# Cross attention: values times probabilities as pairs of 64-row matmuls into two PSUM banks

**Trace summary.** One profiled execution on the slowest core, in us unless ns is written; L12 is line 12 of the kernel. 1 busy time (PEld: TensorE's weight loads), 2 busy tenths in 40 slices (PEclk: granted clock), 3 DMA queues, 4 the chain that ended last, 5 costly groups with the idle time before them and its releaser, 6 DMA issues.

```text
span 853.1 us, 14312 instructions
## 1 busy us (share of the span) xinstructions
PE 749.6 (88%) x5024; PEld 618.8 (73%) x5024; DVE 687.9 (81%) x1115; ACT 375.6 (44%) x998; POOL 460.3 (54%) x422
## 2 busy tenths in 40 slices
PE   5769897667689999999999999999989998999693
PEld 5648795556577787878778787877878787787571
DVE  6797898896987869687786968778696877869897
ACT  4577695544335234343523434352343434334332
POOL 4863555653657356354735635473564547354245
PEclk9889999789989999999999999999999999999886
DMA  8000000004030201201020120102012010000002
GB/s 303 2 0 2 1 1 13 19 19 151 10 136 4 73 2 49 74 0 49 0 74 0 49 74 0 49 0 74 0 49 74 0 49 6 7 0 25 1 3 96
DMA packets 9518, 32.80 MB, mean 38 GB/s; under 512 B 1296, under 2 KB 1424, under 8 KB 7056
## 3 DMA queue, kind: packets, MB, share of 16 engines
q1 hardware_dynamic: 9104, 31.37, 10.4%
q0 software_dynamic: 384, 1.05, 0.4%
HBM read 30.32 MB, written 2.10 MB: 38 GB/s over the span
## 4 chain that ended last, share of the span: by engine, by line
PE 55%; DVE 28%; issue 14%; DMA 1%; POOL 1%; ACT 0%; DVEq 0%; SPq 0%; POOLq 0%
PE bank L324 16%; PE bank L326 15%; PE bank L325 15%; PE bank L520 5%; DVE rope_s_sb L1252 4%; DVE rope_s_sb L1251 4%; DVE pT2l_sb L1386 1%; DVE mx_sb L1294 1%; DVE pT1l_sb L1326 1%; DVE rot_sb L1248 1%; DVE stat_sb L1159 1%; DVE xn_sb L1168 1%; DMA wq_raw_sb<-wq 1%; DVE vdl_sb L1262 1%; PE bank L439 1%
## 5 line engine op out<-in xcount | busy, mean ns | idle before, releaser
L324 PE MATMUL bank<-xTh_sb,wqh_sb 128*128 128x512 f32 (+1 forms) x320 | 123.3, 385 | 2.8 <-DVE rope_s_sb L1252 2.5
L325 PE MATMUL bank<-xTl_sb,wqh_sb 128*128 128x512 f32 (+1 forms) x320 | 121.2, 379 | 0.0
L326 PE MATMUL bank<-xTh_sb,wql_sb 128*128 128x512 f32 (+1 forms) x320 | 121.1, 379 | 0.0
L324 PE MATMUL bank<-woh_sb,o2h_sb 128*128 128x512 f32 x256 | 103.7, 405 | 2.6 <-DVE o2l_sb L1268 2.6
L325 PE MATMUL bank<-wol_sb,o2h_sb 128*128 128x512 f32 x256 | 101.4, 396 | 0.0
L326 PE MATMUL bank<-woh_sb,o2l_sb 128*128 128x512 f32 x256 | 101.2, 395 | 0.0
L651 ACT ACTIVATE q2h_sb<-rot_sb 128x512 bf16<-128x512 f32 x64 | 40.4, 631 | 137.3 <-DVE rot_sb L1255 137.3
L1255 DVE TENSOR_TENSOR rot_sb<-rot_sb,rope_s_sb 128x512 f32<-128x512 f32 x80 | 85.6, 1070 | 3.4
L1075 POOL TENSOR_TENSOR s_sb<-s_sb,rs_sb 128x512 f32<-128x512 f32 x30 | 30.7, 1046 | 94.0 <-DVE rs_sb L1382 94.0
L943 POOL TENSOR_TENSOR wol_sb<-wo_raw_sb,woh_sb 128x512 fp32r<-128x512 f32 x36 | 46.2, 1319 | 53.9 <-ACT woh_sb L651 53.9
L324 PEld LDWEIGHTS bank<-xTh_sb,wqh_sb 128*128 128x128 f32 x320 | 61.8, 193 | 14.7 <-DVE rope_s_sb L1252 2.2
(11 more groups left out here) (219 smaller groups left out, 2420.3 us busy)
## 6 DMA issues: line engine op xcount, KB each, us to landing
wq_raw_sb<-wq SPq DMA_DIRECT2D x9, 1024.0 KB, 7.4
wo_raw_sb<-wo SPq DMA_DIRECT2D x8, 1024.0 KB, 4.8
wv_raw_sb<-wv SPq DMA_DIRECT2D x9, 256.0 KB, 2.7
wk_raw_sb<-wk SPq DMA_DIRECT2D x9, 256.0 KB, 3.4
x_sb<-x SPq DMA_DIRECT2D x8, 256.0 KB, 7.2
wq_raw_sb<-ctxT SPq DMA_DIRECT2D x2, 1024.0 KB, 5.1
out<-x_sb SPq DMA_DIRECT2D x8, 256.0 KB, 2.0
s_sb<-mask SPq DMA_DIRECT2D x4, 128.0 KB, 4.7
```

Source lines behind the costliest of these rows:

```text
L324: nc.tensor.matmul(o, lhs[0], rhs[0], start=first, stop=False)
L325: nc.tensor.matmul(o, lhs[0], rhs[1], start=False, stop=False)
L326: return nc.tensor.matmul(o, lhs[1], rhs[0], start=False, stop=last)
```

**Timings so far.**

| | before |
|---|---|
| time, median of 3 | 854.26 us |
| time of the profiled execution, its span | 853.1 us |
| PE busy | 749.6 us (88%) |
| DVE busy | 687.9 us (81%) |
| POOL busy | 460.3 us (54%) |
| ACT busy | 375.6 us (44%) |
| cross-attention steps, 170 to 790 us: PE, DVE busy | 578.04, 494.73 us of 620 |
| granted PE clock there | 0.97 |

**Computes.**

```python
k = jnp.repeat(k, GROUPS, axis=1)
v = jnp.repeat(v, GROUPS, axis=1)
scores = jnp.einsum('bhqd,bhkd->bhqk', q, k) / jnp.sqrt(jnp.float32(D))
scores = jnp.where(mask == 0, jnp.float32(-1000000000.0), scores)
attn = jax.nn.softmax(scores, axis=-1)
x = jnp.einsum('bhqk,bhkd->bhqd', attn, v)
x = x.transpose(0, 2, 1, 3).reshape(nb, q_len, H * D)
return x @ Wo
```

**Modification.** The two batches of a pair are multiplied by matmuls of 64 rows each, one from partitions 0 to 63 and one from 64 to 127, in turn, into bank 0 and bank 1 of one PSUM tensor. The values have no zero blocks any more. Two pairs of batches fill both banks; they are read by one ACT and one DVE instruction of 1024 elements a partition, where two of 512 were. So there are two such hand-overs per step instead of four, and the second half of `attend2` stands as one piece ahead of output projection 1. The values themselves are written by one ACT and one DVE instruction of 128 partitions, not two of 64. The score tiles s2 share their memory with the first output tile.

```diff
-NO = 4
+NO, NOU = 4, 2
...
-            v2 = [sb(late, f"v2{h}", [P, HB // 2, 2, P], F32R) for h in "hl"]
-            s2 = [sb(late, f"s2_{c}", [P, 2, 4, T]) for c in range(2)]
+            v2 = [sb(late, f"v2{h}", [P, HB // 2, P], F32R) for h in "hl"]
+            with ExitStack() as scores:
+                s2 = [sb(scores, f"s2_{c}", [P, 2, 4, T]) for c in range(2)]
+            o2 = [[sb(late, f"o2{h}{i}", [P, 2 * J, 2, T], F32R) for h in "lh"][::-1] for i in range(2)]
...
-            o2 = [[sb(late, f"o2{h}{i}", [P, J, P], F32R) for h in "hl"] for i in range(2)]
...
+        both = common.enter_context(nc.psum_tensor("both", [P, 2, 512], F32))
+        OU = [both[:, b, :] for b in range(2)]
...
+        attended = both[:, :, :].rearrange("p b (u t) -> p b u t", t=T)
...
             def project_out2(i, t):
-                pe.wait_ge(a2.ou_lo, count(NO * i + t + 1))
+                if t % 2 == 0:
+                    pe.wait_ge(a2.ou_lo, count(NOU * i + t // 2 + 1))
...
             def attend2(i, t):
-                c = t // 2
-                pe.wait_ge(a2.tr_lo, count(TR2 * i + c + 2))
-                for b in range(2):
-                    m = passes(OU[t % 2][:, b * 256:(b + 1) * 256], [h[:, t, b, :] for h in v2],
-                               [h[:, t % 2, :, :].rearrange("p a c -> p (a c)") for h in pT2[c]], True, True)
-                m.then_inc(a2.ou, 1)
+                c, cols = t // 2, slice(t % 2 * 256, t % 2 * 256 + 256)
+                if t % 2 == 0:
+                    pe.wait_ge(a2.tr_lo, count(TR2 * i + c + 2))
+                if t == 2:
+                    pe.wait_ge(a2.ou_lo, count(NOU * i + 1))
+                for n, (u, v) in enumerate([(0, 0), (0, 1), (1, 0)]):
+                    for b in range(2):
+                        rows = slice(b * T, (b + 1) * T)
+                        m = nc.tensor.matmul(OU[b][:, cols], v2[u][rows, t, :],
+                                             pT2[c][v][rows, t % 2, :, :].rearrange("p a c -> p (a c)"),
+                                             start=n == 0, stop=n == 2)
+                if t % 2:
+                    m.then_inc(a2.ou, 1)
...
                     projected(0)
                     attend2(i - 1, 2)
+                    attend2(i - 1, 3)
                     projected(1)
-                    attend2(i - 1, 3)
                     projected(2)
...
             def values_hi2(i):
                 act.wait_ge(a2.tr, count(TR2 * i + 1))
-                v = TR[0][:, :].rearrange("p (b d) -> p b d", b=4)
-                rounded(v2[0][0:64, :, 0, :], v[0:64])
-                rounded(v2[0][64:128, :, 1, :], v[64:128]).then_inc(a2.tr_hi, 1)
+                rounded(v2[0][:, :, :], TR[0][:, :].rearrange("p (b d) -> p b d", b=4)).then_inc(a2.tr_hi, 1)
...
+            def out_hi2(i, c):
+                act.wait_ge(a2.ou, count(NOU * i + c + 1))
+                rounded(by_batch(o2[c][0]), attended).then_inc(a2.ou_hi, 1)
...
+            def out_lo2(i, c):
+                dve.wait_ge(a2.ou_hi, count(NOU * i + c + 1))
+                tt(by_batch(o2[c][1]), attended, f32(by_batch(o2[c][0])), ALU.subtract).then_inc(a2.ou_lo, 1)
...
                 turn(3)
                 lo(0)
-                lo(1)
                 turn(4)
                 add(0)
-                lo(2)
+                lo(1)
...
                 add(1)
-                lo(3)
...
                 add(2)
...
-                tt(v2[1][0:64, :, 0, :], v[0:64], f32(v2[0][0:64, :, 0, :]), ALU.subtract)
-                tt(v2[1][64:128, :, 1, :], v[64:128], f32(v2[0][64:128, :, 1, :]), ALU.subtract).then_inc(a2.tr_lo, 1)
+                tt(v2[1][:, :, :], TR[0][:, :].rearrange("p (b d) -> p b d", b=4), f32(v2[0][:, :, :]),
+                   ALU.subtract).then_inc(a2.tr_lo, 1)
```

More of the change, by code:

```diff
@@ L177, in build @@
         y3 = [v[:, :] for v in rot]
-        banks = [common.enter_context(nc.psum_tensor(f"bank{i}", [P, 512], F32)) for i in range(8)]
-        PJ, SC, TR, OU = banks[0:2], banks[2:4], banks[4:6], banks[6:8]
+        banks = [common.enter_context(nc.psum_tensor(f"bank{i}", [P, 512], F32)) for i in range(6)]
+        PJ, SC, TR = banks[0:2], banks[2:4], banks[4:6]
+        both = common.enter_context(nc.psum_tensor("both", [P, 2, 512], F32))
+        OU = [both[:, b, :] for b in range(2)]
         ident = const[:, C_ID:C_ID + P]
@@ L253, in norm_bank, with one_out, by_batch @@
             return TR[0] if 4 <= n < 2 * NT - 2 else TR[n % 2]
+        def one_out(bank):
+            return bank.rearrange("p (b j t) -> p b j t", b=2, j=J)
+        attended = both[:, :, :].rearrange("p b (u t) -> p b u t", t=T)
+        def by_batch(o):
+            return o[:, :, :, :].rearrange("p u b t -> p b u t")
         def pieces(raw_or_split):
@@ L386, in project_out2 @@
                 for j in range(J):
-                    m = passes(SC[t % 2][:, :], [h[:, j, :] for h in o2[t % 2]], [h[:, j, :] for h in wo], j == 0, j == J - 1)
+                    mine = [h[:, J * (t % 2) + j, :, :].rearrange("p b t -> p (b t)") for h in o2[t // 2]]
+                    m = passes(SC[t % 2][:, :], mine, [h[:, j, :] for h in wo], j == 0, j == J - 1)
                 m.then_inc(a2.wo, 1)
@@ L630, in _ @@
             attend2(last, 2)
+            attend2(last, 3)
             turn_quantized(1)
             projected(1)
-            attend2(last, 3)
             feed(0)
@@ L767, in _ @@
                     act.wait_ge(a1.ou, t + 1)
-                    out_hi(t, OU[0], o1[0]).then_inc(a1.ou_hi, 1)
+                    rounded(o1[0][:, :, :].rearrange("p j (b t) -> p b j t", b=2), one_out(OU[0])).then_inc(a1.ou_hi, 1)
                 if ahead and u in (1, 2, 3):
@@ L850, in step2 @@
                     out_hi2(i - 1, 0)
-                    out_hi2(i - 1, 1)
                 query(3)
@@ L856, in step2 @@
                 if not first:
-                    out_hi2(i - 1, 2)
+                    out_hi2(i - 1, 1)
                 middle(i, hf, 4)
-                if not first:
-                    out_hi2(i - 1, 3)
                 next_piece(4)
@@ L915, in _ @@
             out(0)
-            out(1)
             keep_turned(0)
@@ L919, in _ @@
             integers(2)
-            out(2)
+            out(1)
             keep_turned(1)
-            out(3)
             keep_turned(2)
@@ L1267, in out_lo @@
                 h, l = (v[:, :, :].rearrange("p j (b t) -> p b j t", b=2) for v in o)
[L1268 to L1272, removed]
+                return tt(l, bank, f32(h), ALU.subtract)
+            def out_lo2(i, c):
+                dve.wait_ge(a2.ou_hi, count(NOU * i + c + 1))
+                tt(by_batch(o2[c][1]), attended, f32(by_batch(o2[c][0])), ALU.subtract).then_inc(a2.ou_lo, 1)
             def add_out2(i, hf, t):
@@ L1301, in _ @@
                     dve.wait_ge(a1.ou_hi, (n - 5) // 2 + 1)
-                    out_lo(OU[0], o1).then_inc(a1.ou_lo, 1)
+                    out_lo(one_out(OU[0]), o1).then_inc(a1.ou_lo, 1)
                 if 0 <= n - 1 < B:
@@ L1457, in step2 @@
                     statistics1(2 * NT - 1)
-                    for h in v2:
-                        nc.vector.memset(f32(h[0:64, :, 1, :]), 0.0)
-                        nc.vector.memset(f32(h[64:128, :, 0, :]), 0.0)
                     norm(2 * NT - 1)
```

**Forecast.** It took PE, nearly always busy, and waits for DVE's remainders to set the cross-attention steps' pace; an average 0.5 us over 15 to 16 steps gave minus 8 us, start and tail maybe minus 0.5: 846 us, range 838 to 855.

**Outcome.** The kernel now needs 0.51% more time.

| | before | after |
|---|---|---|
| time, median of 6 runs each | 854.09 us (853.33 to 856.21) | 859.29 us (857.07 to 859.88) |
| ratio, 95% interval | | 1.0051 (1.0038 to 1.0064) |
| span of the profiled execution | 853.1 us | 857.7 us |
| short step, long step | 36.20, 38.57 us (38.0 in the first and the last two) | 36.30, 38.49 us |
| tail | 50.8 us | 53.6 us |

The account below looks back on a forecast made before the run.

Parts of the forecast that it names:

- 64-row matmuls on two halves of the array run side by side: Attend matmuls of a step: 24 at 0.117 us each, 2.8 us, expected to run two at a time, saving about 1.4 us.
- each half of attend so gets 0.7 us shorter: Both attend halves of a step: half of the 1.4 us of PE work saved falls in each.
- projection 0 would start 0.3 us later: First output projection of a step: PE is ready at 524.7 but waits for the joint eviction, ending near 525.7.
- the estimated 1.22 us: VectorE's joint eviction of 1024 elements ahead of projection 0: 689 ns each for two, less one fixed cost.
- the first half's gain is lost behind it: First attend half of a step: its 0.7 us saving is lost, as projection 0 waits for the output remainder.
- The second half's 0.7 us is kept: Second attend half of a step: its saving counts, as its eviction hides behind projection 1.
- 0.4 us shorter: Net saving forecast for a step at full clock: 0.35 to 0.4 us.
- steps in which the clock drops keep about 1 us: Steps with lowered clock: PE bounds them ahead of the wait too, so they should keep about 1 us.
- the tail changes by minus 0.5 us at most: Start and tail of the kernel, outside the repeated steps: together maybe minus 0.5 us.
- The rival named in the forecast: Attend stays at 2.8 us, joint eviction delays both projections 0.3 us or more a step: about 860 us; slower given 0.11.

**Why the prediction was wrong.**

The forecast was 846 us (838 to 855), faster with a chance of 0.82. The kernel took 859.29 us, where the kernel before took 854.09: a ratio of 1.0051 (1.0038 to 1.0064), slower.

In what follows a step is the time from one first score mask of VectorE to that of the next step; short steps (36 us) and long ones (38 us) alternate, seven of each. The tail runs from the last such mask to VectorE's last instruction. Projections 0 to 3 are the four output projections of a step. The low part is what VectorE computes from attend's result after ScalarE's high part.

The main cause: the pairs made PE's work shorter, but not what the steps wait for. Those are two hand-overs per step from PE over ScalarE and VectorE to the output projection, and the same change made them longer, from 512 to 1024 elements. PE was busy 2.5 us less in a pair of steps, and the pair took 74.8 us before and after. The tail, where the joint hand-over starts the output projection 0.7 us later, got 2.8 us longer. Two runs show the cause in the steps: with VectorE's first low part of each step split back into two instructions, and nothing else, the kernel took 854.13 us (ratio 0.9994); with ScalarE's second read also moved ahead of work that waits for a rotation, it took 848.64 us (ratio 0.9934, 0.9917 to 0.9952), 10.7 us less than the change, with the same pairs and still a tail of 53.5 us. Whether the kernel before would gain from that move too was not tried, so not all of the 848.64 us is owed to the pairs.

Point by point:

- That 64-row matmuls on two halves of the array run side by side: right. Twelve take six places of 0.117 us. The Trainium skill says the same on the page "TensorEngine Tiling (Array Packing)", section "Tiling Modes", where different tiles execute in parallel, and the trace agrees.
- That each half of attend so gets 0.7 us shorter: mis-sized. The first half, which starts out of a wait, got 0.5 us shorter, and the second, which stands between projections, 0.3 us. With the pairs, the way from one output projection over the second attend half to the next cost 1.1 us more than without attend, and with matmuls of all 128 rows, where nothing overlaps, 1.43 us. About 0.4 us go at the two changes between 128-row and 64-row matmuls, where the distances of starts are 0.32, 0.22, 0.21 and 0.34 us instead of 0.23, 0.12, 0.12 and 0.23. The Trainium skill states on the same page, section "Key Properties", that changing the tiling mode drains the engine. The trace agrees, with about 0.2 us for each change: the first 128-row matmul behind the pairs is followed after 0.34 us, just as the first one out of an idle wait is.
- That projection 0 would start 0.3 us later because of the joint low part: right. In a short step it started 21.83 us into the step, against 21.52 before, and 21.29 with the low part split. The joint instruction took the estimated 1.22 us. That the first half's gain is lost behind it was right as well: with 128-row matmuls in attend projection 0 started at the same 21.83 us.
- "The second half's 0.7 us is kept, since its eviction hides behind projection 1": this is the step that failed. In short steps the eviction did hide, but only 0.2 us were kept: the 0.3 us above, less 0.1 us for the slow second start of projection 0, which now comes out of a wait. That is less than the 0.3 us of delay, so the short step got 0.1 us longer and not 0.4 us shorter. In long steps the eviction did not hide. ScalarE's joint read began at 28.3 us into the step, as it queued behind a rotation, and with VectorE's joint part the hand-over ended at 30.6 us, just as projection 1 did. So a second hand-over stood right behind the first, and lifting the first alone moved nothing: with the first low part split, projection 2 stood 0.7 us for the second, and the steps stayed at 38.47 us. With both lifted they took 37.67 us.
- That steps in which the clock drops keep about 1 us, being bound by PE: wrong. Before, four of the seven long steps had a stretch at 1.2 GHz near the attend matmuls (38.57 us, against 38.0 in the other three). After, four had one as well, yet all seven took 38.5 us. With the lower clock projection 0 had started at 23.9 us into the step without waiting for VectorE; after, VectorE's joint part ended at 23.7 us and let it start at 23.8, so the shorter attend had almost nothing to win. PE waited 0.3 us for that part in the steps with the lower clock and 1.9 us in later ones without it. The four steps gained 0.1 us each and the other three lost 0.5 us each.
- That the tail changes by minus 0.5 us at most: wrong, it is 2.8 us longer, more than half of the loss. The joint low part starts projection 0 there 0.7 us later, and PE stayed at 1.2 GHz through nine of its twelve matmuls instead of four: 4.46 us from the first start to the last instead of 3.62 us. Why the clock stayed low is open. It stayed low through eight of them also with 128-row attend matmuls, which keep PE as long as before (2.73 us for twelve), so the shorter attend is not needed for it; PE's wait ahead of the projection was 1.6 to 2.2 us in every kernel with joint ScalarE reads and 0.44 us before. VectorE also does the whole second low part, 1.2 us, ahead of the second addition to x, and what that costs was not separated. With the low parts of the tail split the tail was 0.9 us shorter in the trace and still 1.9 us longer than before; that kernel's time, 858.64 us, is not told apart from the change's.

The sum, from the two profiled executions: the steps 1.8 us longer (0.1 us more for each of seven short ones, 0.5 us more for each of three long ones, 0.1 us less for each of the other four), the tail 2.8 us. That is 4.6 of the 4.7 us between the two spans. By medians the change cost 5.2 us.

The rival named in the forecast, that the pairs don't overlap while the joint hand-over delays both projections that it feeds, came close in time (860 us) by luck: they overlap. With 128-row matmuls, which don't, and the same joint hand-overs the kernel took 862.16 us. Its other half, the delay by the joint hand-over, is what happened.

**What to carry to other kernels.**

Before valuing a faster stage by the engine's busy time, follow the result it hands over: if the consumer waits for an eviction, a larger eviction, though cheaper per element, can delay the first consumer by up to the whole of its second half (here 0.5 us, of which 0.3 us reached the projection). Merging two evictions costs where somebody waits for the first. A queue that stands at an unrelated wait, here ScalarE at a rotation, turns the merged eviction into a stall; move the read ahead of it. A short burst of half-array matmuls between full-array ones must earn back both changes of shape, here 0.4 us of 0.7 us.

**What the runs showed of the hardware.**

- The order of the matmuls of the two array halves in the program made no difference. Three of one half and then three of the other took the same 0.91 us as the alternating order, with the two halves side by side. The Trainium skill, page "TensorE: Matmul & The Clock Gate", section "Part 3: Packing small matmuls — row/col tiling", has matmuls start and end strictly in program order; the trace disagrees in the records, where each kind of matmul stands twice in a row, once for each half, and in the sum: in order, with only neighbours of different halves overlapping, these twelve would need nine places of 0.117 us and not six. The records name the kind of matmul and not the half, and that the instructions were reordered before they reached PE is not excluded by them.
- A change between 128-row and 64-row matmuls cost PE about 0.2 us in each direction, spread over two distances between starts (0.32 and 0.22 us instead of 0.23 and 0.12, and 0.21 and 0.34 us instead of 0.12 and 0.23).
- VectorE's 1024 elements from two banks took 1.22 us and ScalarE's 1.02 us, against 0.69 and 0.59 us for 512. As two in a row took VectorE only 1.29 us, a merge saves it less than 0.1 us.
- In long steps of the changed kernel the granted clock made no difference to the length: 38.47 us with a stretch at 1.2 GHz (mean 0.96) and 38.50 us without, as PE waited for VectorE in either.
